# A decoder's context attention: its keys and values made inside the drain of the delta rule's pipeline, in that stage's buffers

### What does this kernel compute?

```python
x = _layernorm(x + _L0_attn_ref(x, ...))            # projections, short convolution, delta rule, output projection
x = _layernorm(x + _L0_xattn_ref(x, ctx, Wq, Wk, Wv, Wo))
...
def _L0_xattn_ref(x, c, Wq, Wk, Wv, Wo):            # 16 heads of 64, N = 128 context tokens
    q = (x @ Wq).reshape(B, S, H, D).transpose(0, 2, 1, 3)
    k = (c @ Wk).reshape(B, N, D, H).transpose(0, 3, 2, 1)
    v = (c @ Wv).reshape(B, N, D, H).transpose(0, 3, 1, 2)
    mask = jnp.all(c == 0, axis=-1)[:, None, None, :]
    scores = jnp.where(mask, -jnp.inf, jnp.einsum('bhsd,bhdn->bhsn', q, k) * scale)
    out = jnp.einsum('bhsn,bhnd->bhsd', jax.nn.softmax(scores, axis=-1), v)
    return out.transpose(0, 2, 1, 3).reshape(B, S, H * D) @ Wo
```

### What was edited?

The delta rule's weights, columns, convolution products, lines, convolution output and beta weights move to one set of buffers that both stages own (`ContextStart`); context attention's tensors are views into them. In the drain, SyncE loads the value weights and the context when the last projection is made, the key weights when the last convolution is joined, and, once the values are made, the query weights and the columns of tiles 0 and 1. In step 17 TensorE makes the four value jobs and the eight key jobs, spread between the jobs that were there, in the two PSUM banks of the projections, and ScalarE copies them out. VectorE makes the not-zero mask in step 17 and the bias in step 19, after four matmuls with ones. Context attention keeps the loads of the output weights and the rest, and starts with the first tile's queries. A function `first_queries` is defined but not called.

```diff
@@ -249,7 +249,39 @@
 RMS_EPS = 1e-6
-def delta_rule_attention(nc, x_in, xT_in, weights, consts, x_out, xT_out):
+class ContextStart:
+    def __init__(self, nc, ctx, w, ctxT):
+        def tile(name, shape):
+            return ctx.enter_context(nc.sbuf_tensor(f"both_{name}", shape, F32, side="right"))
+        self.w, self.ctxT = w, ctxT
+        self.mats = tile("mats", [P, 3, KB, D])
+        self.columns = tile("columns", [P, 2, KB, B * P])
+        self.product = tile("product", [P, 2 * (TAPS - 1) * KB * B * P])
+        self.line = tile("line", [P, 3 * KB * B * (TAPS - 1 + P)])
+        self.conv = tile("conv", [P, 3 * KB * B * P])
+        self.beta_w = tile("beta_w", [P, KB, P])
+        mats = self.mats[:].rearrange("p i k n -> p (i k n)")
+        big = KB * CH * CD
+        self.wv = mats[:, 0:big].rearrange("p (k n) -> p k n", k=KB)
+        self.wq = self.wv
+        self.cT = mats[:, big:big + KB * B * CTX].rearrange("p (k b n) -> p k b n", k=KB, b=B)
+        self.filled = mats[:, big + KB * B * CTX:big + 2 * KB * B * CTX].rearrange("p (k n) -> p k n", k=KB)
+        later_q = mats[:, big:big + PAIRS * B * P].rearrange("p (i b t) -> p i b t", i=PAIRS, b=B)
+        first_q = self.conv[:, 0:PAIRS * B * P].rearrange("p (i b t) -> p i b t", i=PAIRS, b=B)
+        self.qT = [first_q, later_q]
+        self.v = self.columns[:].rearrange("p i k n -> p (i k n)").rearrange("p (b n) -> p b n", b=B)
+        self.wk = self.product[:, 0:big].rearrange("p (k n) -> p k n", k=KB)
+        self.wo = self.product[:, 0:big].rearrange("p (k n) -> p k n", k=PAIRS)
+        self.kT = self.product[:, big:big + PAIRS * B * CTX].rearrange("p (i b n) -> p i b n", i=PAIRS, b=B)
+        self.xT = [self.line[:, i * KB * B * P:(i + 1) * KB * B * P].rearrange("p (k n) -> p k n", k=KB) for i in range(2)]
+        self.ones = self.beta_w[:, 0]
+        self.bias = self.beta_w[:, 1:3]
+def delta_rule_attention(nc, x_in, xT_in, weights, consts, x_out, xT_out, both):
...
@@ -417,16 +452,45 @@
                     sp.dma_start(xT_out_view[n.slot()].rearrange("s p n -> (s p) n"), newT[:].rearrange("p k b t -> p (k b t)")).then_inc(newT_stored, 16)
                     sp.dma_start(x_out_view[tokens(n)], new[:]).then_inc(new_stored, 16)
+                def load_values():
+                    sp.wait_ge(projected, len(GROUPS) * STEPS)
+                    sp.dma_start(both.wv, both.w["wv"].rearrange("(k p) n -> p k n", p=P)).then_inc(wv_here, 16)
+                    sp.dma_start(both.cT, both.ctxT.rearrange("(k p) b n -> p k b n", p=P)).then_inc(wv_here, 16)
+                def load_keys():
+                    for i in range(3):
+                        sp.wait_ge(joined[i], JOIN_OPS * STEPS)
+                    sp.dma_start(both.wk, both.w["wk"].rearrange("(k p) n -> p k n", p=P)).then_inc(wk_here, 16)
+                def load_queries():
+                    sp.wait_ge(next_made, VALUES)
+                    sp.dma_start(both.wq, both.w["wq"].rearrange("(k p) n -> p k n", p=P)).then_inc(wq_here, 16)
+                    sp.wait_ge(taps_made, TAP_OPS * STEPS)
+                    sp.wait_ge(first_made, TAP_OPS * STEPS)
+                    sp.wait_ge(history, 3 * STEPS)
+                    sp.wait_ge(newT_stored, 16 * 2)
+                    for i in range(2):
+                        sp.dma_start(both.xT[i].rearrange("p k n -> p (k n)"), xT_out_view[i:i + 1].rearrange("s p n -> (s p) n")).then_inc(first_here, 16)
                 def step(n):
                     t1, t2, t3, t4 = n.back(1), n.back(2), n.back(3), n.back(4)
                     if n:
                         load_columns(n)
                     if t3:
                         load_rows(t3)
+                    if n.index == STEPS:
+                        load_values()
+                    if n.index == STEPS + 1:
+                        load_keys()
+                        load_queries()
                     if t4:
                         store(t4)
                 unrolled(sp, STEPS, 4, step)
+                sp.wait_ge(wv_here, 32)
+                sp.wait_ge(wk_here, 16)
+                sp.wait_ge(wq_here, 16)
+                sp.wait_ge(first_here, 32)
                 sp.wait_ge(new_stored, 16 * STEPS)
                 sp.wait_ge(newT_stored, 16 * STEPS)
@@ -508,6 +572,9 @@
                         add_bias(t3)
                     if n:
                         copy_history(n, 1)
+                    if n.index == STEPS + 1:
+                        pool.wait_ge(betas_made, STEPS)
+                        pool.memset(both.ones, 1.0).then_inc(ones_made, 1)
...
                     mm.then_inc(newT_made, 1)
+                def next_bank(j):
+                    if j < 2:
+                        pe.wait_ge(lined, len(GROUPS) * STEPS)
+                        pe.wait_ge(beta_done, 2 * STEPS)
+                    else:
+                        pe.wait_ge(next_kept, j - 1)
+                    return b_proj[:, j % 2]
+                def values(j):
+                    bank = next_bank(j)
+                    if j == 0:
+                        pe.wait_ge(wv_here, 32)
+                    for k in range(KB):
+                        mm = pe.matmul(bank, both.cT[:, k, j // 2, :], both.wv[:, k, (j % 2) * 512:(j % 2 + 1) * 512], start=k == 0, stop=k == KB - 1)
+                    mm.then_inc(next_made, 1)
+                def keys(i):
+                    bank = next_bank(VALUES + i)
+                    if i == 0:
+                        pe.wait_ge(wk_here, 16)
+                    for k in range(KB):
+                        mm = pe.matmul(bank[:, 0:B * CTX], both.wk[:, k, i * P:(i + 1) * P], both.cT[:, k].rearrange("p b n -> p (b n)"), start=k == 0, stop=k == KB - 1)
+                    mm.then_inc(next_made, 1)
+                def first_queries(j):
+                    bank = next_bank(VALUES + KEYS + j)
+                    if j == 0:
+                        pe.wait_ge(wq_here, 16)
+                        pe.wait_ge(first_here, 32)
+                    for i in range(2):
+                        for k in range(KB):
+                            pair = 2 * j + i
+                            mm = pe.matmul(bank[:, i * B * P:(i + 1) * B * P], both.wq[:, k, pair * P:(pair + 1) * P], both.xT[0][:, k], start=k == 0, stop=k == KB - 1)
+                    mm.then_inc(next_made, 1)
+                def count_filled():
+                    pe.wait_ge(masked, MASK_OPS * STEPS)
+                    pe.wait_ge(ones_made, 1)
+                    pe.wait_ge(filled_made, 1)
+                    for k in range(KB):
+                        mm = pe.matmul(b_kk[:, 0, 0:B * CTX], both.ones, both.filled[:, k], start=k == 0, stop=k == KB - 1)
+                    mm.then_inc(counted, 1)
                 def step(n):
                     t1, t2, t3, t4 = n.back(1), n.back(2), n.back(3), n.back(4)
+                    draining, ending, last = n.index == STEPS + 1, n.index == STEPS + 2, n.index == STEPS + 3
                     if t1:
                         project(t1, 7)
+                    if draining:
+                        values(0)
                     if t3:
                         predict(t3, 2)
                     if t1:
                         project(t1, 8)
+                    if draining:
+                        values(1)
                     if t3:
                         update(t3, 2)
                     if t1:
                         project(t1, 9)
+                    if draining:
+                        values(2)
                     if t3:
                         outputs(t3, 0)
+                    if last:
+                        count_filled()
                     if t4:
                         project_out(t4, 0)
                     if t3:
@@ -630,6 +749,8 @@
                         outputs(t3, 2)
                     if t1:
                         project(t1, 10)
+                    if draining:
+                        values(3)
                     if t3:
                         step_state(t3, 2)
                     if t1:
@@ -638,28 +759,41 @@
                         predict(t3, 3)
                     if t1:
                         project(t1, 12)
+                    if draining:
+                        keys(0)
                     if t3:
                         update(t3, 3)
                     if t4:
                         turn_new(t4, 0)
                     if n:
                         project(n, 0)
+                    if draining:
+                        keys(1)
                     if t3:
                         outputs(t3, 3)
                     if n:
                         project(n, 1)
+                    if draining:
+                        keys(2)
                     if t3:
                         step_state(t3, 3)
                     if t1:
                         keys_keys(t1, 0)
                     if n:
                         project(n, 2)
+                    if draining:
```

(118 more changed lines are left out.)

21 lines of the change are left out of this document (5 added, 16 removed).

### What does the profiler show before the change?

One profiled execution on the slowest core, in us unless ns is written; L12 is line 12 of the kernel. 1 busy time (PEld: TensorE's weight loads), 2 busy tenths in 40 slices (PEclk: granted clock), 3 DMA queues, 4 the chain that ended last, 5 costly groups with the idle time before them and its releaser, 6 DMA issues. The chain is left out here.

```text
span 2895.7 us, 83026 instructions
## 1 busy us (share of the span) xinstructions
PE 2574.3 (89%) x35314; PEld 1816.0 (63%) x35336; DVE 2235.2 (77%) x4040; ACT 1411.6 (49%) x2549; POOL 506.2 (17%) x661
## 2 busy tenths in 40 slices
PE   7798888898987768999999987897779999998998
PEld 5666666666665537766776664443367777765665
DVE  3898998889998516888888884987768888870886
ACT  7667657765675102333333223544356666641454
POOL 2233322332233100000000000004501111110122
PEclk9899999999997679999999998998989999998999
DMA  2000111110101040122211113538951212213332
GB/s 86 21 15 33 55 40 33 33 55 33 40 33 40 33 190 15 51 67 71 61 59 52 59 59 126 180 113 279 325 160 44 88 59 78 69 62 106 120 114 79
DMA packets 172717, 234.24 MB, mean 81 GB/s; under 512 B 17858, under 2 KB 94018, under 8 KB 171332
## 3 DMA queue, kind: packets, MB, share of 16 engines
q1 hardware_dynamic: 172356, 229.01, 23.9%
HBM read 136.18 MB, written 92.80 MB: 79 GB/s over the span
## 5 line engine op out<-in xcount | busy, mean ns | idle before, releaser
L722 ACT ACTIVATE delta_product<-delta_line,delta_conv_w 128x256 f32<-128x256 f32 x576 | 248.6, 496 | 7.1 <-DVE delta_conv L892 5.9
L1285 PE MATMUL ctxatt_banks<-ctxatt_xT,ctxatt_wq 128*128 128x256 f32 x1024 | 232.4, 380 | 2.9 <-ACT ctxatt_qT L1361 2.1
L1324 PE MATMUL ctxatt_banks<-ctxatt_wo,ctxatt_oT 128*128 128x512 f32 x512 | 229.4, 601 | 4.9 <-DVE ctxatt_norm_y L1436 4.9
L1285 PEld LDWEIGHTS ctxatt_banks<-ctxatt_xT,ctxatt_wq 128*128 128x128 f32 x1024 | 189.6, 190 | 28.5 <-ACT ctxatt_qT L1361 3.3
L949 DVE TENSOR_TENSOR delta_squares<-delta_t_sys 128x30 f32<-128x30 f32 (+14 forms) x480 | 178.1, 371 | 12.5 <-issue 0.2
L952 DVE TENSOR_TENSOR delta_t_sys<-delta_t_sys,delta_squares 128x30 f32<-128x30 f32 (+14 forms) x480 | 163.4, 341 | 16.5
L704 ACT ACTIVATE delta_line<-delta_banks,delta_proj_b 128x256 f32<-128x256 f32 x192 | 88.0, 458 | 173.5 <-PE delta_banks L533 173.4
L1324 PEld LDWEIGHTS ctxatt_banks<-ctxatt_wo,ctxatt_oT 128*128 128x128 f32 x512 | 95.8, 192 | 116.1 <-issue 109.6
L1371 ACT ACTIVATE ctxatt_probsT<-ctxatt_banks 128x512 f32<-128x512 f32 x128 | 69.4, 594 | 190.1 <-PE ctxatt_banks L1306 190.1
L596 PE MATMUL delta_banks<-delta_woT,delta_oT 128*128 128x512 f32 x256 | 133.0, 668 | 27.7 <-DVE delta_norm_y L1011 22.9
L1361 ACT ACTIVATE ctxatt_qT<-ctxatt_banks 128x512 f32<-128x512 f32 x64 | 38.2, 597 | 228.2 <-PE ctxatt_banks L1285 228.2
(11 more groups left out here) (356 smaller groups left out, 6287.6 us busy)
## 6 DMA issues: line engine op xcount, KB each, us to landing
h<-ffn_hid SPq DMA_DIRECT2D x66, 256.0 KB, 2.0
ffn_hid<-h SPq DMA_DIRECT2D x6, 1536.0 KB
delta_xT<-xT SPq DMA_DIRECT2D x16, 512.0 KB, 4.7
delta_x<-x SPq DMA_DIRECT2D x16, 512.0 KB, 3.6
xT<-delta_newT SPq DMA_DIRECT2D x16, 512.0 KB, 2.8
x<-delta_new SPq DMA_DIRECT2D x16, 512.0 KB, 4.0
ctxatt_xT<-xT SPq DMA_DIRECT2D x16, 512.0 KB, 4.8
ctxatt_x<-x SPq DMA_DIRECT2D x16, 512.0 KB, 4.9
```

Of the source, the lines that this page charges most:

```text
L722: made = act.activation(slot(n, i)[:, j - 1, g].rearrange("p (b t) -> p b t", b=B), line[:, i, g, :, j:j + P], ACT.Copy, scale=conv_w[:, i ...
L1285: mm = pe.matmul(b_q[:, i * B * P:(i + 1) * B * P], wq[:, k, pair * P:(pair + 1) * P], xT_sb[:, n.parity, k], start=k == 0, stop=k == KB - 1)
L1324: mm = pe.matmul(b_o[:], oT[:, b, k, :], wo[:, k, :], start=k == 0, stop=k == PAIRS - 1)
```

### What were the times without the change?

| | before |
|---|---|
| median of 3 runs | 2899.11 us |
| lowest, highest | 2895.47, 2906.67 us |
| the profiled execution: its own time | 2897.46 us |
| its span | 2895.7 us |
| mean granted TensorE clock | 0.951 |
| TensorE matmul busy | 2574.3 us (89%) |
| VectorE busy | 2235.2 us (77%) |
| ScalarE busy | 1411.6 us (49%) |
| GpSimd busy | 506.2 us (17%) |

### What did the forecast say?

In step 17 it took VectorE's solve as the longer chain, with TensorE idle only 15.4 us against 30.0 us of jobs. Its terms, -40.9 + 11 + 4 = -26 us, gave 2873 us, range 2861 to 2886 us.

### Did it help?

New time over old: 0.9956, so close to no change.

The kernel took 2887.74 us (median of 16 runs, 2882.1 to 2894.34) against 2901.01 us before (16 runs, 2895.15 to 2906.67): a ratio of 0.9956, 95% interval 0.9947 to 0.9965, or 13.3 us less.

A forecast was written before the change was run, and what follows sets the result against it.

The forecast's parts named there:

- the start of context attention: Between context attention's first issue and first queries: all 40.9 us leave the critical path, weights and first columns being in place.
- a longer drain: Step 17 of the drain: the added jobs cannot all hide in TensorE's idle time, so it grows by about 11 us.
- queries that begin at the low clock: Context attention's first queries: they start on an engine idled over the barrier, at the low clock, +4 us.
- 30 us of work: Step 17: the value and key jobs take 16.1 + 13.9 = 30.0 us, against 15.4 us of TensorE idle time.
- dense work raises the clock: Step 17: the jobs raise TensorE's clock from 0.61 and shrink the old work, giving back some 2 us.
- The value jobs: Step 17: the first three stand before the output projection on which VectorE's solve waits, about 7 us of delay.
- The failing step: Step 17: the last key jobs stand before the last tile's first update, about 6 us more delay.
- all data in place: At context attention's start: weights and first columns are there when the barrier opens; no wait for loads in the drain's sum.
- The mask's count: Step 19 of the drain: the mask's matmuls fit in waits, with nothing added to the sum.
- The rival in which the clock stays at half in the drain: Step 17: jobs take about 60 us, the drain grows by 45 us, kernel near 2907 us; no separate chance given.
- The milder one: Step 17: all 30 us of the jobs are paid, kernel at 2892 us; no separate chance given.

### Why the forecast of 2873 us missed

The kernel took 2887.74 us, 1.7 us above the range of 2861 to 2886 us. Its sum was -40.9 us for the start of context attention, +11 us for a longer drain, and +4 us for queries that begin at the low clock: -26 us in all. Measured were -37.8, +17.6 and +2.5 us in the two profiles, -17.7 us together, and 13.3 us less in the medians. The drain is the time from VectorE's last sum of tile 15's convolution to the first load of context attention.

**The main cause of the outcome.** The keys and values did leave the start of context attention, but TensorE made them in a drain in which VectorE already waited for TensorE: 44.9 us before, 62.7 us after, 17.8 us more, while VectorE's own work stayed at 51 us and the drain grew by 17.6 us. With the twelve jobs left out of the drain the kernel took 2871.18 us instead of 2887.74 us, and its drain 116.1 us instead of 130.0 us. So of the 37.8 us won at the stages' border some 14 to 17 us were paid back in the drain for the jobs. With the loads of the key and query weights left out too, the drain was 112.7 us, as before the change; the kernel took 2868.96 us, and the runs of these last two kernels overlap, so that the loads cost some 3 us is not shown by the times.

**How 30 us of work became 17.6 us.** In the drain TensorE's busy time rose from 70.3 to 94.2 us. The jobs make 32.7 us of that (four value jobs of 4.83, 3.70, 3.70 and 3.70 us, key jobs of 16.8 us together), the mask's count 3.6 us; so the old work fell from 70.3 to about 58 us, as the granted clock of the drain rose from 0.65 to 0.82 of 2.4 GHz. Idle time fell only from 42.1 to 35.8 us. 36.3 - 12.4 - 6.3 = 17.6 us. The forecast was right that dense work raises the clock and that the clock pays back: an output projection of 6.24 us at the low clock took 3.70 us between the value jobs. The Trainium skill, "TensorE: Matmul & The Clock Gate", section "What's actually happening", says of this clock that "the default state is throttled, and activity releases the throttle"; this trace agrees, with 0.65 before and 0.82 after in the drain.

**The value jobs were priced well.** They were to delay the output projection on which VectorE's solve waits by about 7 us, and some 2 us were to come back from the higher clock. The projection began 12.4 us into the drain before and 19.5 us after, 7.1 us later, and was itself 2.5 us shorter; VectorE's sum behind it came 18.7 us into the drain before and 23.2 us after: 4.5 us.

**The failing step: the key jobs were put at about 6 us.** Tile 15's first update, the matmuls with its solved systems, began 42.7 us into the drain before and 61.0 us after, 18.4 us later. Less the 4.5 us of the value jobs, that is 13.8 us. Two things were mis-sized.

- A wait was put at nothing: the forecast had all data in place. But SyncE takes its queue in order, and the load of the key weights stood behind the load of tile 14's rows, which waits for tile 13's norm; it was issued at 967.2 us, and TensorE stood 5.0 us idle in front of the first key job, which then ran at the low clock in 3.75 us where the next took 1.89. With that load put ahead of the rows the update began 6.1 us earlier, 1.0 us of it gained ahead of the key jobs; the drain was 125.8 us, and the kernel took 2881.8 us. So 5.1 of the 7.8 us too many are the late load; the run with the earlier load shows it.
- The jobs themselves cost more than thought. With the weights early the first update came 54.9 us into the drain, 12.2 us later than before, and VectorE's sum behind the output projection 3.5 us later; that leaves 8.7 us for the key jobs, against 6 forecast. Half of it is the last three, which take 5.45 us between tile 15's first prediction and its first update, 6.06 us from start to start where before it was 1.78: 4.3 us. Moved to step 19, they left a gap 4.7 us shorter there, and the drain was 126.9 us. Some 3 us more are the two jobs ahead of that prediction, which outlast VectorE's work.

**The rest of the drain.** The delay was 18.4 us at tile 15's first update and 17.6 us at the end of the drain. The mask's count was to fit in a wait, and did: it took 3.6 us, and the wait for VectorE's transpose behind it fell from 4.75 to 1.38 us.

**The start of context attention.** Instead of all 40.9 us, 37.8 us left the path. The forecast let the first queries begin with the stage; in the code written, SyncE releases the columns of tile 0 only after it has issued the four loads of the stage, 3.1 us. Released first, the queries began with the stage. The low clock cost 2.5 us, not 4: the first query job took 5.59 us where the next took 3.72.

**What stays open.** The three stretches give -17.7 us, the medians -13.3 us (the interval is 10.2 to 15.4 us). The difference of the two, 4.4 us, lies in code that did not change, and no run explains it. The buffers at another place, with nothing else changed, gave a ratio of 0.9999 (0.9986 to 1.0013), so they are not shown to cost anything; and single profiles of the same drain differ by 2 to 3 us. Another 1.9 us of the miss is the base: the forecast started from 2899.11 us, the median of 3 runs, and 16 runs gave 2901.01. The rival in which the clock stays at half in the drain, which would have given 2907 us, did not come: the clock there rose to 0.82. The milder one, all 30 us of the jobs paid, with 2892 us, came closer to the measured time than the forecast did, but by luck: it had the drain 12.4 us too long, the forecast 6.6 us too short.

### What carries over to other kernels?

Work moved into the drain of a pipeline is free only up to the idle time of its engine, and an engine that is already busy most of it hides little (here it was busy 63% of the drain, and its idle time fell by 6.3 us for 36.3 us of added work): count the idle time between the jobs it already has, and look at what stands right behind each new job. A load that is to arrive in time has to stand in the issuing queue ahead of anything that waits for later work; the same goes for a release that costs nothing. Count what a higher clock gives back to the old work too: here it was 12 us of 70.

### What did the runs show of the hardware that was not expected?

Where TensorE runs small matmuls in straight-line code, it stops again and again with nothing to wait for that the profile shows. In the kernel with neither the twelve jobs nor the loads of the key and query weights, exactly 127 matmul records lie between the stops of 2.28 and 1.88 us (10 + 64 + 53) and again between those of 1.88 and 1.86 us (11 + 4 + 112), each record with a weight load beside it, so some 254 instructions. In the kernel before, two such stretches of 127 records follow each other too, and other stops stand 382 and 634 records apart, three and five times as many. Before the change these stops come to 12.1 us of the 112.4 us of the drain, the longest 2.40 us; a further 5.9 us that the profile gives no releaser for ends 0.1 us after VectorE's write of the states, and is a wait for VectorE. In the changed kernel only one such stop, of 0.37 us, falls between 942 and 1004 us, where the dense jobs stand between the small matmuls. The instruction queue moved 4.55 MB in 278 packets over the span, 16.4 KB each. The Trainium skill, "Runtime: NRT & Kernel Launch", section "Instruction fetch mechanics", says that instructions are refilled in blocks of 16 KiB, or 256 instructions, over a DMA queue of the engine's own, and that the cost of a block's border is mostly hidden. The size and the spacing agree with this trace; the cost does not: stops of up to 2.40 us stand open in the drain of the kernel before, beside 32 x 32 matmuls that start some 17 ns apart (64 in 1.08 us). That the stops are waits for instructions is a reading of these numbers, no run shows it directly. Without the twelve jobs, two of the stops took 3.25 and 4.33 us while 2 MB loads kept the DMA engines 90% busy (966 to 978 us); without those loads too, 1.88 and 1.86 us. That is one profile of each. And after the idle stretch of 5.0 us in front of the key jobs of the changed kernel the next job ran at the low clock (3.75 us instead of 1.89 us), so the late load was paid twice.
